# Layer 0's scan steps placed at four positions of an expert block, two steps and ten scatters moved around the stage's start

### What is the reference?

```python
xn = _layernorm(x)
s = _L0_attn_ref(xn, ...)          # selective scan, 2 sequences x 1024, 16 states
g = _silu(_L0_ffn_ref(xn, ...))    # 8 experts, top 2
x = x + s * g

# scan, for each of the 16 states n
dA_cumsum = jnp.exp(...reverse cumsum of delta * A...)
xs = jnp.cumsum(dB_u * dA_cumsum, axis=1) / (dA_cumsum + 1e-12)
y = jnp.einsum('bldn,bln->bld', xs, C) + u * D

# each expert: 128 -> 512 -> 512 -> 128
h = gelu(x @ W1 + b1)
h = gelu(h @ W2 + b2)
y = h @ W3 + b3
```

### Which lines change?

The steps go to four positions ("quarters") of an iteration: at its start, after group 0 and after group 1 of the second product, and ahead of the third product; successive steps are three quarters apart. Each step's decays are made singly, one step ahead. Steps 0 and 1 run before the first block; the last step falls in iteration 22 and no longer in 23. POOL issues 22 scatters (11 tiles) in `scan_inputs` and 10 at the start of the expert stage. All six first weight pieces are fetched before the wait for the scatters.

```diff
+EARLY_TILES = 11
+
+def scatter_tile(kit, arrivals, sorted_rows, places, slots_dram, j):
+    for k in range(TOP0):
+        kit.nc.gpsimd.indirect_dma_start(slots_dram, bass.IndirectOffsetOnAxis(ap=places[:, k, j:j + 1], axis=0),
+                                         sorted_rows[:, k, j, :], None).then_inc(arrivals.scattered, 16)
...
             pool.wait_ge(arrivals.filled, 16)
-            for j in range(NT):
-                for k in range(TOP0):
-                    nc.gpsimd.indirect_dma_start(...)
+            for j in range(EARLY_TILES):
+                scatter_tile(kit, arrivals, sorted_rows, places, slots_dram, j)
...
-    def scan_steps(i, half):
-        return [k for k in range(n_steps) if 3 * k // 2 == 2 * i + half]
+    LEAD = 2
+    def scan_steps(i, quarter):
+        return [k for k in range(LEAD, n_steps) if 3 * (k - LEAD) + 1 == 4 * i + quarter]
...
-            for b in range(2):
-                fetch(0, b)
+            for n in range(3):
+                for b in range(2):
+                    fetch(n, b)
             sp.wait_ge(arrivals.scattered, 16 * TOP0 * NT)
             for b in range(2):
                 fetch_rows(b)
-            for b in range(2):
-                fetch(1, b)
-            for b in range(2):
-                fetch(2, b)
...
+            for k in range(LEAD):            # PE
+                spread_step(k)
             turn_rows(0)
...
-                for k in scan_steps(i, 1):
-                    spread_step(k)
+                    for k in scan_steps(i, {0: 1, 1: 2, 3: 3}[m]) if m != 2 else ():
+                        spread_step(k)
...
-            def decays(steps):
-                for k in steps:
-                    if k >= 3:
-                        act.wait_ge(shared, k - 2)
-                    if k == steps[0]:
-                        nc.scalar.preload_act_table_set("exp_and_others")
+            def decays(k):
+                if k >= 3:
+                    act.wait_ge(shared, k - 2)
+                nc.scalar.preload_act_table_set("exp_and_others")
...
+            def decays_of(i, quarter):
+                for k in scan_steps(i, quarter):
+                    if k + 1 < n_steps:
+                        decays(k + 1)
+
+            for k in range(LEAD + 1):
+                decays(k)
             for i in range(n_blocks + 2):
-                steps = scan_steps(i + 1, 0) + scan_steps(i + 1, 1)
-                if i == 0:
-                    decays(scan_steps(0, 0) + scan_steps(0, 1))
+                decays_of(i, 0)
...
-                    if m == 1 and steps:
-                        decays(steps)
+                    if m != 2:
+                        decays_of(i, {0: 1, 1: 2, 3: 3}[m])
...
+            for k in range(LEAD):            # DVE
+                scan_step(k)
             take_rows(0)
             for i in range(n_blocks + 2):
-                for k in scan_steps(i, 0):
-                    scan_step(k)
-                if i + 1 < n_blocks:
-                    take_rows(i + 1)
-                for k in scan_steps(i, 1):
-                    scan_step(k)
+                for quarter in range(4):
+                    if quarter == 2 and i + 1 < n_blocks:
+                        take_rows(i + 1)
+                    for k in scan_steps(i, quarter):
+                        scan_step(k)
...
+            for j in range(EARLY_TILES, NT): # POOL
+                scatter_tile(kit, arrivals, sorted_rows, places, slots_dram, j)
+            for k in range(LEAD):
+                add_step(k)
```

More of the change, by code:

```diff
@@ L324, in _ @@
             pool.wait_ge(arrivals.filled, 16)
-            for j in range(NT):
-                for k in range(TOP0):
-                    nc.gpsimd.indirect_dma_start(slots_dram, bass.IndirectOffsetOnAxis(ap=places[:, k, j:j + 1], axis=0),
-                                                 sorted_rows[:, k, j, :], None).then_inc(arrivals.scattered, 16)
+            for j in range(EARLY_TILES):
+                scatter_tile(kit, arrivals, sorted_rows, places, slots_dram, j)
         @block.tensor
@@ L713, with experts_and_scan @@
 X_RING = 5
-def experts_and_scan(kit, arrivals, dram, slots_dram, results_dram, block_experts, xn, h1, h2, delta, stacked, du, suffix, y,
+def experts_and_scan(kit, arrivals, sorted_rows, places, dram, slots_dram, results_dram, block_experts, xn, h1, h2, delta, stacked, du, suffix, y,
                      decays_at, work_at, scan_at, small_at):
@@ L871, in gelu @@
                 group[0] = g + 1
-            def decays(steps):
-                for k in steps:
-                    if k >= 3:
-                        act.wait_ge(shared, k - 2)
-                    if k == steps[0]:
-                        nc.scalar.preload_act_table_set("exp_and_others")
[L880 to L884, removed]
+            def decays(k):
+                if k >= 3:
+                    act.wait_ge(shared, k - 2)
+                nc.scalar.preload_act_table_set("exp_and_others")
+                of = slice(k % 2 * SEQ, (k % 2 + 1) * SEQ)
+                nc.scalar.activation(decay[k % 3], kit.slot(delta)[:, of], ACT.Exp,
+                                     scale=a_neg[:, k // 2:k // 2 + 1]).then_inc(decay_ready, 1)
+                nc.scalar.activation(share[k % 3], kit.slot(suffix)[:, of], ACT.Tanh, bias=kit.c("half_log_eps"),
+                                     scale=a_half[:, k // 2:k // 2 + 1]).then_inc(share_ready, 1)
+            def decays_of(i, quarter):
[4 more added lines that the diff above has]
+                decays(k)
             for i in range(n_blocks + 2):
-                steps = scan_steps(i + 1, 0) + scan_steps(i + 1, 1)
-                if i == 0:
-                    decays(scan_steps(0, 0) + scan_steps(0, 1))
+                decays_of(i, 0)
                 if i < n_blocks:
@@ L959, in give_back @@
                                                  rows_out[b % 2][:, h * P:(h + 1) * P], None).then_inc(arrivals.returned[b % 2], 16)
+            for j in range(EARLY_TILES, NT):
+                scatter_tile(kit, arrivals, sorted_rows, places, slots_dram, j)
+            for k in range(LEAD):
+                add_step(k)
             for i in range(n_blocks + 2):
-                for k in scan_steps(i, 0) + scan_steps(i, 1):
-                    add_step(k)
+                for quarter in range(4):
+                    for k in scan_steps(i, quarter):
+                        add_step(k)
                 if i >= 2:
@@ L2271, in layer0 @@
     scan_inputs(kit, arrivals, tokens, places, slots_dram, [(slots1_dram, fill_dram, arrivals.filled1), (slots3_dram, fill3_dram, arrivals.filled3)], XN, low=9, delta=10, suffix=11, rows=15, stacked=14, rest=16, du=13, y=12)
-    experts_and_scan(kit, arrivals, dram, slots_dram, results_dram, block_experts, XN, h1=15, h2=16, delta=10, stacked=14, du=13,
+    experts_and_scan(kit, arrivals, tokens, places, dram, slots_dram, results_dram, block_experts, XN, h1=15, h2=16, delta=10, stacked=14, du=13,
                      suffix=11, y=12, decays_at=7, work_at=17, scan_at=3, small_at=2)
```

### What did one profiled run look like?

The page is one execution under the profiler, slowest core; times in us unless marked ns, Lnnn a source line. Parts: engine busy times, 40 slices in busy tenths (PEclk is TensorE's granted clock), DMA queues, the critical chain, the costliest instruction groups (busy, mean ns, idle before and its releaser), DMA issues. The chain is left out here.

```text
span 2061.2 us, 30969 instructions
## 1 busy us (share of the span) xinstructions
PE 1642.8 (80%) x11260; PEld 846.9 (41%) x11260; DVE 1362.7 (66%) x1762; ACT 1043.8 (51%) x1780; POOL 491.7 (24%) x627
## 2 busy tenths in 40 slices
PE   4279989865599999968589697599999957796983
PEld 3057767754122222257357243212222223264761
DVE  3465666634699999644355554599999936486446
ACT  2366656633279999912222223359999931201222
POOL 0724444430144334225000000122332203000220
PEclk7589999987689999989699698679999977796996
DMA  4434444420232220045200000132221000100321
GB/s 164 139 124 138 146 136 128 136 90 1 27 41 37 38 40 20 14 118 175 79 0 1 0 0 0 17 39 29 30 30 21 10 4 21 45 1 3 117 88 41
DMA packets 82409, 117.89 MB, mean 57 GB/s; under 512 B 29264, under 2 KB 55888, under 8 KB 78704
## 3 DMA queue, kind: packets, MB, share of 16 engines
q1 hardware_dynamic: 63280, 98.54, 18.9%
q0 software_dynamic: 14656, 13.81, 2.2%
q10 hardware_dynamic: 4320, 3.55, 0.6%
HBM read 84.23 MB, written 22.39 MB: 52 GB/s over the span
## 5 line engine op out<-in xcount | busy, mean ns | idle before, releaser
L1304 ACT ACTIVATE slots<-psum 128x512 f32<-128x512 f32 x1024 | 556.4, 596 | 107.6 <-PE psum L1186 91.1
L1247 DVE TENSOR_REDUCE scratch<-psum 128x1 f32<-128x1024 f32 x512 | 587.1, 1216 | 26.3 <-PE psum L1172 24.4
L1172 PE MATMUL psum<-slots 48*128 48x512 bf16 x1024 | 333.1, 410 | 45.7 <-DMA slots<-experts 35.0
L1151 PE MATMUL psum<-slots 128*32 128x256 f32 x4096 | 326.9, 392 | 13.1 <-ACT slots L1160 13.1
L1186 PE MATMUL psum<-slots 51*128 51x512 bf16 x1024 | 312.7, 386 | 0.2
L798 PE MATMUL psum<-slots,experts 128*128 128x256 f32 x920 | 224.2, 401 | 11.4 <-ACT slots L870 11.4
L798 PEld LDWEIGHTS psum<-slots,experts 128*128 128x128 f32 x920 | 182.2, 203 | 46.9 <-ACT slots L870 14.6
L1172 PEld LDWEIGHTS psum<-slots 48*128 48x128 bf16 x1024 | 60.4, 95 | 287.2 <-DVE scratch L1247 198.4
L1151 PEld LDWEIGHTS psum<-slots 128*32 128x32 f32 x4096 | 82.4, 108 | 230.6 <-ACT slots L1304 120.8
L1224 POOL DMA_DIRECT2D slots<-scratch x256 | 144.9, 576 | 54.0 <-DVE scratch L1237 48.6
L2046 POOL DMA_INDIRECT results<-slots x76 | 72.8, 957 | 326.0 <-DVE slots L1909 236.3
(11 more groups left out here) (303 smaller groups left out, 2503.4 us busy)
## 6 DMA issues: line engine op xcount, KB each, us to landing
experts<-experts_in SPq DMA_DIRECT2D x23, 1026.0 KB, 5.0
experts<-experts_in SPq DMA_DIRECT2D x23, 384.0 KB, 3.2
experts<-experts_in SPq DMA_DIRECT2D x15, 578.0 KB, 3.9
slots<-slots SPq DMA_DIRECT2D x61, 129.0 KB, 3.0
experts<-experts_in SPq DMA_DIRECT2D x23, 320.0 KB, 3.0
slots<-experts SPq DMA_DIRECT2D x128, 48.0 KB
experts<-experts_in SPq DMA_DIRECT2D x23, 258.0 KB, 3.3
slots<-results SPq DMA_DIRECT2D x20, 256.0 KB, 4.3
```

Source lines behind the costliest of these rows:

```text
L1151: last = nc.tensor.matmul(kit.bank(7)[32 * j:32 * j + 32, at:at + CH // 2], v[:, KT * b + t, h:h + 2, :], probs[:, (4 * g + j) % RING, at: ...
L1172: last = nc.tensor.matmul(kit.bank(2 * (n % 2) + c), qs[rows, r, t * P:(t + 1) * P], ks[rows, r, c * CH:(c + 1) * CH], start=True, stop=True)
L1247: nc.vector.tensor_reduce(neg_max[:, p % 2, a, t:t + 1], wide_a(n), AX.X, ALU.max, negate=True).then_inc(maxed, 1)
L1304: nc.scalar.activation(probs[:, u % RING, :], bank_b(u), ACT.Exp, scale=scale).then_inc(exped, 1)
```

### How fast was the old version?

| | |
|---|---|
| measured, median of 3 | 2062.01 us (2055.57 to 2065.5) |
| the profiled execution | 2063.06 us, span 2061.2 us |
| mean granted clock of TensorE | 0.867 |
| PE / DVE / ACT / POOL busy over the span | 80% / 66% / 51% / 24% |
| first matmul of `experts_and_scan` (turning the first rows) | at 106.71 us, after waiting for the rows' DMA |
| last third product (L834) of the stage | starts at 444.43 us, 2.02 us long |
| 192.40 to 234.80 us, three iterations: busy PE / DVE / ACT / POOL | 37.53 / 26.93 / 27.44 / 18.89 us of 42.40, clock 0.96 |

### Faster or slower?

New time over old: 0.9953, so close to no change.

The changed kernel took 2046.24 us (median of 10 runs, 2039.09 to 2054.85), the kernel before 2055.3 us (10 runs, among them the three with the median of 2062.01). The ratio is 0.9953, 95% interval [0.9931, 0.9974]: about 9.7 us faster, between 5 and 14. The profiled executions have spans of 2061.2 and 2046.3 us; this pair lies further apart (14.9 us) than the medians.

What follows compares the result with a forecast made beforehand. TensorE was taken as busiest in the expert stage, losing waits placed by scan steps. Savings of 12 (20 full iterations) + 5 (iteration 23) + 2.5 (start) gave about 19 us, so 2043 us, range 2026 to 2056.

Steps and rivals of the forecast that it cites:

- The class that was given the best chance: Whole kernel: faster by over 0.5%, chance 0.78; within 0.5% had 0.16 and slower 0.06.
- Spacing removes the second spreading's wait of 3.50 us: Expert stage: with steps spaced, the second spreading's 3.50 us wait for VectorE after two back-to-back steps goes.
- Two swaps in three iterations stall TensorE 2.2 us each, the delayed copy of turned rows adds 0.7: Two of four swaps, behind group 3, lose 2.2 us each; a step behind group 0 delays the copy some 0.7 us.
- the sum: Three iterations: 35.5 + 4.4 + 0.7 = 40.6 us, 1.8 us less, about 12 us over 20 full iterations.
- The 35.5 us for three iterations without any of these waits: Three dense iterations of 11.54 us and the fourth spreading of 0.9 us would take about 35.5 us.
- Iteration 23 without a step and its wait saves 5 us: Iteration 23, emptied of its step and that step's wait, gives some 5 us.
- The start gains 2.5 us: Start of expert stage: two leading steps save about 5 us, less rows arriving 2 to 3 us later, so 2 to 3.

Runs made afterwards that it cites:

- Without the outer swaps: Changed kernel with decays at the iteration's start and ahead of the third product using Gelu, so swapping no table: 2017.35 us against 2062.12, ratio 0.9785.

### Why was the prediction right in direction and half wrong in size?

The forecast was 2043 us, some 19 us faster. Measured were 2046.24 us, which is in the range of 2026 to 2056, but a gain of 9.7 us with an interval of 5 to 14, which leaves 19 out. That the two times lie so close is in part luck: the 19 us were taken off the first median of 2062.01 us, and ten runs of the kernel before gave 2055.3. The class that was given the best chance, faster by over 0.5%, was narrowly missed with 0.47%.

**The main cause.** The gain comes from spacing the scan steps. Two steps at one place made TensorE wait 3.50 us for VectorE once in three iterations (30.2 us of such waits in the stage before, 4.2 after), and the clock often fell to 1.2 GHz behind that wait. With the spacing alone, without leading steps or moved scatters, the kernel was 10.1 us faster and the next stage began 12.2 us earlier, against 13.4 for the whole change. Most of what spacing could win was given back by ScalarE: each step swaps its function table, which keeps ScalarE from Gelu for 4.9 us, and the swaps at the iteration's start and ahead of the third product leave TensorE waiting for Gelu. With those swaps alone taken out, the middle 20 iterations (from the first third product to the 21st) fell from 270.4 to 243.4 us, against 281.1 in the kernel before, and the kernel was 44.3 us faster than before. With as many swaps taken out inside the second product they stayed at 270.4.

**"Spacing removes the second spreading's wait of 3.50 us": right.** None was left in the middle iterations.

**"Two swaps in three iterations stall TensorE 2.2 us each, the delayed copy of turned rows adds 0.7": right mechanism, sizes off.** The waits were 0.90 and 2.00 us for Gelu and 0.86 us for the copy, 3.76 us together where the sum had 5.1. The sum added the copy's wait to a swap's, but in the trace they share one stretch: from the last hidden group ahead of the third product to the delayed group it is 5.95 us where TensorE waits 0.86 and then 0.90 us (160.26 to 166.21), and 6.11 us where it waits 2.00 us alone (173.87 to 179.98). On the other hand the sum had no term for the clock. Three iterations took 39.95 us without a drop and 41.6 with one, 41.07 on average over six such sets (246.42 us), against 42.63 before (255.78); the forecast had 40.6 against 42.37. The saving was 10.8 us over the 20 iterations and not 12. The 35.5 us for three iterations without any of these waits, with which the sum began, were right: without swaps three iterations took 36.58 us, with the 0.86 in it. Of the 10.7 us that the middle got shorter, 7.1 are idle time of TensorE and 3.6 its busy time. The busy time fell because less of it was run at half clock (drops cost 11.1 us before and 6.7 after), a part that the forecast did not have.

**"Iteration 23 without a step and its wait saves 5 us": right in size, half right in its reason.** It took 8.69 us, not 14.76, and 8.70 when the leading steps were kept with the old positions. But with the spacing alone, where a step is still in it, it took 9.78: 5.0 of the 6.1 us come from ending the double step, with its wait of 3.51 us and the slow matmuls behind it, and only 1.1 us from the empty iteration.

**"The start gains 2.5 us": this step failed.** The forecast let the rows come 2 to 3 us later and had the two leading steps save 5 us behind them. Instead the first third product started 2.6 us later than before. The rows came 1.8 us later, and from the first turned rows to the first third product the time rose from 39.28 to 40.01 us. The larger reason is the main cause again. Iteration 1 has no third product before it that would cover a swap at its start, so TensorE waited 3.78 us for Gelu and then ran 18 matmuls at half clock in 5.84 us, where 4.15 is usual; the wait is 1.78 us longer than the 2.00 of later iterations, which is just the time from the start of a third product to the next matmul (174.74 to 176.52). Without the outer swaps that stretch took 35.67 us, 4.3 less. The other reason is that even this is only 3.6 us less than before, and not 5. Iteration 0 has no second product, so steps 2 and 3 still follow each other directly, and TensorE waited 4.24 us for VectorE as it had before (4.23). The estimate had treated the first iterations like the later ones. This is 5 us of the missing gain.

**What is left.** The parts sum to 14.3 us up to the last but one block, 13.4 at the next stage. The runs give 9.7. The rest of the program took 1595 to 1604 us in the traces, so one pair of traces can't settle these 4 us, and no cause is claimed for them.

**The price of a swap.** In the changed kernel the load of the table, the two decays and the load back took 4.87 us in all, where the parts alone are 1.28 + 1.15 + 1.23 + 1.28 = 4.94. The Trainium skill ("ScalarE: Activation LUTs", What ACT_TABLE_LOAD costs) puts a switch of the set at 1283 ns plus about 1380 ns of drain. The trace agrees with the first figure and shows no drain; the measurement decides.

### What carries over to other kernels?

The cost of a pause on a helper engine is what is left of it after the work that its consumer has queued up behind the buffers between them; so put it where the longest groups follow, and count that queue for the first iterations too, in which part of the work is missing. Here taking 15 swaps out of one place changed nothing, and taking 14 out of another took 27 us, with the clock, off the middle iterations. When waits of TensorE are removed or added, add a term for the granted clock: in the changed kernel a set of three iterations was 1.7 us longer whenever it fell. And where several parts of a change remove the same wait, as spacing and the empty iteration 23 do here, count it once.

### What did the runs show of the hardware that I had not expected?

- A wait of TensorE of 2.00 us was followed by half clock at 179.98 us and not at 221.60; of the six in the middle iterations of the changed kernel four were. The wait of 3.50 us in the kernel before cost between 0 and 3.0 us on top. The windows show 0.50 and 1.00 as levels of the clock. The Trainium skill ("TensorE: Matmul & The Clock Gate", What's actually happening) knows two levels only, 1.2 and 2.4 GHz, and a moment of change that varies; the windows agree.
- A table load by hand is carried out even when the set is active. At the start of the expert stage the changed kernel loads it twice, with no Gelu between (timeline of ACT, changed kernel):

```profile
114.12 1.28 ACT L884 ACT_TABLE_LOAD   x1
...
117.72 1.28 ACT L884 ACT_TABLE_LOAD   x1
```

- A scatter issued during VectorE's scan lasts until about 0.8 us after it: issued at 90.81 us into a scan from 90.53 to 92.82, it took 2.77 us where 0.96 is usual. A SCALAR_TENSOR_TENSOR of VectorE with two inputs in SBUF did the same in the kernel before: a scatter issued at 62.81 us into one from 62.71 to 63.40 took 1.42 us. The operations of a step that have one input in PSUM stretched none: issued at 89.55 us into one from 89.06 to 90.28, a scatter took 0.96 us. The Trainium skill ("SBUF — State Buffer", SBUF: two separate sides) describes an exclusive lock of a port that VectorE and GpSimd share, taken by VectorE operations with two SBUF inputs; the traces agree.
